# Third layer's end in one stage: last feature norm, turning of tokens, choice of expert and projections

**Profiler page.** One profiled execution on the slowest core, in us unless ns is written; L12 is line 12 of the kernel. 1 busy time (PEld: TensorE's weight loads), 2 busy tenths in 40 slices (PEclk: granted clock), 3 DMA queues, 4 the chain that ended last, 5 costly groups with the idle time before them and its releaser, 6 DMA issues.

```text
span 2136.5 us, 35770 instructions
## 1 busy us (share of the span) xinstructions
PE 1836.6 (86%) x12446; PEld 1208.7 (57%) x12446; DVE 1272.9 (60%) x4327; ACT 997.9 (47%) x2585; POOL 343.4 (16%) x582
## 2 busy tenths in 40 slices
PE   6889588988887999999998888988899845999788
PEld 5455466766664678865557666553544623953333
DVE  3787699999995456763333866250211343479886
ACT  2433477777773323334443233643443213537556
POOL 0000100000000002300000020004063044216642
PEclk9999699999996689989997568989999867979989
DMA  3000200000000000000002100021023103616662
GB/s 117 1 13 13 52 27 27 27 27 27 27 21 35 1 1 2 3 1 1 0 19 85 19 1 1 1 93 33 6 26 53 79 31 83 103 30 108 97 94 42
DMA packets 93281, 76.11 MB, mean 36 GB/s; under 512 B 22320, under 2 KB 85168, under 8 KB 92336
## 3 DMA queue, kind: packets, MB, share of 16 engines
q1 hardware_dynamic: 85424, 65.31, 13.3%
q0 software_dynamic: 7680, 8.53, 2.3%
HBM read 48.86 MB, written 23.51 MB: 34 GB/s over the span
## 4 chain that ended last, share of the span: by engine, by line
PE 57%; DVE 26%; issue 5%; DMA 4%; SPq 3%; ACT 2%; POOL 2%; another core or an unknown queue 1%; PEld 0%; DVEq 0%; PEldq 0%; ACTq 0%; POOLq 0%
PE ps L204 53%; DVE sm L225 6%; DVE wt L225 5%; DVE big L217 3%; DMA d_pt<-big 2%; PE ps L208 2%; PE ps L2531 2%; DVE big L231 1%; SPq L2618 1%; SPq L928 1%; DVE sm L231 1%; DVE big L225 1%; DVE tmp L221 1%; DVE sm L221 1%
## 5 line engine op out<-in xcount | busy, mean ns | idle before, releaser
L213 ACT ACTIVATE tmp<-ps,bi 128x512 f32<-128x512 f32 (+1 forms) x226 | 153.6, 683 | 196.1 <-PE ps L204 182.1
L204 PE MATMUL ps<-big,mw 128*128 128x512 f32 (+3 forms) x476 | 218.4, 551 | 10.0 <-DVEq L252 5.6
L213 ACT ACTIVATE sm<-sm,wt 128x1 f32<-128x1 f32 x480 | 164.9, 344 | 66.0 <-DVE sm L225 17.7
L213 ACT ACTIVATE big<-ps 128x512 f32<-128x512 f32 (+1 forms) x296 | 150.8, 557 | 81.3 <-PE ps L204 78.2
L204 PE MATMUL ps<-big,co 128*128 128x256 f32 (+1 forms) x360 | 141.7, 513 | 45.0 <-ACT big L213 24.6
L231 DVE TENSOR_REDUCE big<-ps 128x2 f32<-128x512 f32 x256 | 161.0, 671 | 22.2 <-PE ps L204 22.1
L204 PEld LDWEIGHTS ps<-ke,big 32*128 32x128 f32 (+2 forms) x1632 | 128.4, 191 | 51.2 <-ACT big L212 36.1
L204 PE MATMUL ps<-ke 48*128 48x256 bf16 (+4 forms) x638 | 126.4, 314 | 32.8 <-DVE big L217 14.2
L204 PE MATMUL ps<-ke,big 32*128 32x128 f32 (+2 forms) x1632 | 147.7, 291 | 4.8 <-DVE tmp L217 0.5
L204 PE MATMUL ps<-tmp,mw 128*128 128x512 f32 x288 | 140.6, 600 | 0.7 <-ACT tmp L212 0.7
L212 ACT ACTIVATE big<-ps 128x256 f32<-128x256 f32 (+4 forms) x244 | 90.3, 380 | 106.2 <-PE ps L204 90.2
(11 more groups left out here) (267 smaller groups left out, 3809.1 us busy)
## 6 DMA issues: line engine op xcount, KB each, us to landing
mw<-d_tab SPq DMA_DIRECT2D x32, 328.0 KB, 3.5
mw<-m SPq DMA_DIRECT2D x2, 4096.0 KB, 12.5
d_pt<-big SPq DMA_DIRECT2D x32, 192.0 KB
ke<-d_pt SPq DMA_DIRECT2D x72, 64.0 KB
big<-d_pt SPq DMA_DIRECT2D x72, 64.0 KB
mw<-d_pt SPq DMA_DIRECT2D x48, 64.0 KB
d_xs<-big SPq DMA_DIRECT2D x1, 2560.0 KB, 14.7
big<-d_xs SPq DMA_DIRECT2D x5, 512.0 KB, 6.5
```

Source lines behind the costliest of these rows:

```text
L204: return e.matmul(out, lhsT, rhs, start=start, stop=stop)
L213: return e.activation(out, in_, f, bias=0.0 if bias is None else bias, scale=scale, **kw)
```

**Timings so far.**

| what | us |
|---|---|
| median of 3 timed runs | 2138.38 (2137.63 to 2139.36) |
| the profiled run | 2138.3 |
| its span, first to last instruction | 2136.5 |
| share of the span: TensorE, VectorE, ScalarE, GpSimd busy | 86%, 60%, 47%, 16% |
| turns, logits, choice, projections, energies | 7.2, 10.3, 23.0, 43.8, 17.0 |

**Reference program.**

```
xn = _layernorm(x)                                     # over 128 features
qkv = (xn @ w_qkv.T + b_qkv)                           # 4096 x 384, then 16 heads of 8
energy = norm(q, axis=-1)                              # a key whose query has under 0.1 of the mean
mask = energy > energy.mean() * 0.1                    #   energy gets score 0
probs = softmax(q k' / sqrt(8) * mask); context = probs v
gate_logits = xn @ gate_w + gate_b                     # 8 experts
top1 = argmax(softmax(gate_logits))                    # one expert for each token
y = relu(xn @ w1[top1] + b1[top1]) @ w2[top1] + b2[top1]
```

**Modification.** The three barriers between LN3 and the projections go, so that norm, turns, choice and projections are one stage, and the stage numbers for which SyncE and GpSimd wait go down accordingly (31 to 28, 32 to 29; the scatters wait for 26 instead of 28, and as before for `t1_ix` and the last copy). On TensorE the logits come first, tile by tile behind the norm's `ln_norm`, then the turns, then the counts and prefix sums, then all query and key matmuls, then all value matmuls. ScalarE copies the first turned quad, takes the exponential, copies the other seven and goes on to queries and keys. VectorE goes from the norm through the choice to the values. The logits move to bank 6, the turns to 4 and 5, queries to 2 and 3, keys to 4 and 5, values to 6 and 7.

```diff
         def top1_pe(e):
-            logits_pe(e, W("gw3"), 8)
+            for t in range(NT):
+                e.wait_ge(ln_norm, NT * LN3.i + t + 1)
+                for k in range(4 * t, 4 * t + 4):
+                    p = mm(e, PS[:, 6, 8 * k:8 * k + 8], XN[:, 128 * k:128 * k + 128], W("gw3"))
+            p.then_inc(lg_ps, 1)
+            for k in range(8):
+                if k > 1:
+                    e.wait_ge(xt_cp, 8 + k - 1)
+                quad(e, PS[:, 4 + k % 2, :], lambda j: XN[:, 512 * k + 128 * j:512 * k + 128 * j + 128]).then_inc(xt_ps, 1)
             e.wait_ge(*t1_cnt(1))
...
+        def top1_act(e):
+            e.wait_ge(xt_ps, 8 + 1)
+            act(e, XU[:, 0:512], PS[:, 4, :], ACT.Copy).then_inc(xt_cp, 1)
+            softmax_act(e, 2, 8)
+            for k in range(1, 8):
+                e.wait_ge(xt_ps, 8 + k + 1)
+                act(e, XU[:, 512 * k:512 * k + 512], PS[:, 4 + k % 2, :], ACT.Copy).then_inc(xt_cp, 1)
...
         def qkv_pe(e):
             for t in range(NT):
                 if t > 1:
+                    e.wait_ge(*l3_qc(t - 1))
+                mm(e, PS[:, 2 + t % 2, :], W("qkv", 0, 128), XN[:, sl(t)]).then_inc(l3_q.sem, 1)
+                if t > 1:
                     e.wait_ge(*l3_kc(t - 1))
-                mm(e, PS[:, t % 2, :], W("qkv", 0, 128), XN[:, sl(t)]).then_inc(l3_q.sem, 1)
-                mm(e, PS[:, 2 + t % 2, :], W("qkv", 128, 256), XN[:, sl(t)]).then_inc(l3_k.sem, 1)
+                else:
+                    e.wait_ge(xt_cp, 8 + 7 + t)
+                mm(e, PS[:, 4 + t % 2, :], W("qkv", 128, 256), XN[:, sl(t)]).then_inc(l3_k.sem, 1)
+            for t in range(NT):
                 if t > 1:
                     e.wait_ge(*l3_vc(t - 1))
...
             ln_pe(e, LN3)
-            barrier(e, st.up())
-            xt_pe(e, 1)
-            barrier(e, st.up())
             top1_pe(e)
-            barrier(e, st.up())
             qkv_pe(e)
```

More of the change, by code:

```diff
@@ L1655, in program, with xt_pe, xt_act @@
         xt_ps, xt_cp = sems("xt_transposed xt_copied")
-        def xt_pe(e, i):
+        def xt_pe(e):
             for k in range(8):
                 if k > 1:
-                    e.wait_ge(xt_cp, 8 * i + k - 1)
+                    e.wait_ge(xt_cp, k - 1)
                 quad(e, PS[:, k % 2, :], lambda j: XN[:, 512 * k + 128 * j:512 * k + 128 * j + 128]).then_inc(xt_ps, 1)
-        def xt_act(e, i, dst):
+        def xt_act(e):
             for k in range(8):
-                e.wait_ge(xt_ps, 8 * i + k + 1)
-                act(e, dst[:, 512 * k:512 * k + 512], PS[:, k % 2, :], ACT.Copy).then_inc(xt_cp, 1)
+                e.wait_ge(xt_ps, k + 1)
+                act(e, XT[:, 512 * k:512 * k + 512], PS[:, k % 2, :], ACT.Copy).then_inc(xt_cp, 1)
         tk_in, tk_pre = sems("tk_mask tk_prefix")
@@ L2392, in qkv_act @@
                 e.wait_ge(*l3_q(t + 1))
[L2393 removed]
+                act(e, QF3[:, sl(t)], PS[:, 2 + t % 2, :], ACT.Identity, bias=B("bqkv", 0, 1)).then_inc(l3_qc.sem, 1)
                 e.wait_ge(*l3_k(t + 1))
[L2395 removed]
+                act(e, KF3[:, sl(t)], PS[:, 4 + t % 2, :], ACT.Identity, bias=B("bqkv", 1, 2)).then_inc(l3_kc.sem, 1)
         def qkv_dve(e):
@@ L2492, in e3_sp @@
             e.wait_ge(s_sx, 512)
-            e.wait_ge(stage_end, 3 * 31)
+            e.wait_ge(stage_end, 3 * 28)
             for g in range(5):
@@ L2658, in attend_pool @@
             e.wait_ge(s_wy, 80)
-            e.wait_ge(stage_end, 3 * 32)
+            e.wait_ge(stage_end, 3 * 29)
             maxparts_pool(e, gn, 0)
@@ L2905, in _ @@
             barrier(e, st.up())
-            xt_pe(e, 0)
+            xt_pe(e)
             barrier(e, st.up())
@@ L2981, in _ @@
             barrier(e, st.up())
-            xt_act(e, 0, XT)
+            xt_act(e)
             barrier(e, st.up())
@@ L3010, in _ @@
             ln_act(e, LN3)
[L3011 to L3015, removed]
+            top1_act(e)
             qkv_act(e)
@@ L3113, in _ @@
             experts_pool(e)
+            e.wait_ge(stage_end, 3 * 26)
+            top1_pool(e)
             e.wait_ge(stage_end, 3 * 28)
-            top1_pool(e)
-            e.wait_ge(stage_end, 3 * 31)
             attend_pool(e, gn)
```

7 lines of the change are left out of this document (3 added, 4 removed).

**Outcome.** Run time went down by 1.0%.

| | median us | runs | ratio to before, 95% interval |
|---|---|---|---|
| before | 2138.18 | 4, 2137.63 to 2139.36 | 1 |
| after | 2118.73 | 4, 2102.85 to 2121.57 | 0.9897 [0.9864, 0.9930] |

What follows compares the result with a forecast made beforehand. Five barriered stages bound it, with TensorE's signals held during dense scatters. An earlier burst (5.5 us) and less projection work left at its end (3.4) gain 8.9: 2138.3 - 8.9 = 2129.4, given as 2129.5; range 2107 to 2137.

Steps and rivals of the forecast that it cites:

- count's matmul: TensorE's expert count behind logits and turns: forecast near 1713.4 instead of 1718.87, 5.5 us earlier.
- lateness begins: TensorE's signals held from the end of keys or first values, 1730 to 1735, inside the scatter burst.
- work left of the projections then: Values not yet done when TensorE's signals become held: 7 to 8.5 us, with one barrier.
- release behind the burst's end: TensorE's held signals come free 4.2 us after the last scatter ends at 1764.8, at 1769.0.
- 35 us for the 7 to 8.5 us of values and one barrier: values end with the burst: Held values run at a quarter rate until 1769.0; energies (17.0) start about 1769.3, end 1786.3 instead of 1795.2.
- the 2.4 us for a slow start of queries and keys: Added to eight tiles' 13.7 us for matmuls at half clock; queries and keys done at 1732.
- rate of 0.25: Projection work passing during the hold, from before: 6.7 us of work in 26.9.
- the signs that it named itself: Count near 1713, first scatter near 1723.5, VectorE's values waits 5 to 12 us, energies starting within 2 us of 1769.
- Rival 2: Hold comes 18.5 us after the first scatter, values and some energies done: gain 14 to 22, 2116 to 2124; chance 0.07.
- the code packet: A 0.02 MB code fetch, taken as TensorE's, 0 to 3 us ahead of the first late signal, marks the hold's start.
- rival 1: No hold of TensorE's signals; scatters bound the expert stage, load near 1766: gain 31, 2107; chance 0.25.
- Rival 3: Signals late from the first scatters (1723.5), 15.9 us of projections undone: 2134.4, or up to 2145.8; chance 0.14.

Runs made afterwards that it cites:

- x3: Changed kernel with 64 more TensorE instructions (waits long met) in the third norm; 2118.97 us, 0.9904 of before.
- x4: Kernel before with 104 more TensorE instructions (waits long met) ahead of the count's matmul; 2138.03 us, 1.0004 of before.
- x2: Changed kernel with GpSimd's scatters moved behind the energies; 2128.43 us, one run.
- x7: Changed kernel with each scatter issued only when the one before has landed; 2149.78 us, 1.0027 of before.
- x9: Changed kernel with GpSimd waiting for all landings ahead of the 9th, 17th and 25th scatter; 2104.27 us, 0.9862 of before.
- x8: Changed kernel with each tile's values matmuls put back right behind its queries and keys; 2131.92 us, 0.9957 of before.
- x11: Changed kernel with GpSimd waiting for all landings ahead of the 17th scatter alone; 2105.96 us, two runs, 0.9867 of before.
- x6: Changed kernel with a square buffer and PSUM bank per energies tile, and two TensorE signals in place of eight; 2120.59 us, 0.9898 of before.
- x12: Changed kernel with eight already met GpSimd waits ahead of each scatter but the first, no landing waited for; 2120.20 us, 0.9939 of before.
- x10: Kernel before with GpSimd waiting for all landings ahead of the 9th, 17th and 25th scatter; 2118.20 us, 0.9934 of before.
- x1: The changed kernel run again as it is; 2120.61 us, 0.9913 of before.

**Why the prediction came out as it did.**

The time, 2118.73, lies in the range of 2107 to 2137 and is faster than before, which had a chance of 0.75; it is 10.8 us under the forecast of 2129.5, so the gain, forecast at 8.9 us, was more than twice that. By its steps, behind the third norm's end:

| step | forecast | measured |
|---|---|---|
| logits done | 11.6, at half clock | 13.0 (1700.23), clock 0.50 |
| count's matmul | 20.4 | 21.1 |
| first scatter; burst | 30.5; 41.3 | 30.9; 41.4 |
| queries and keys done | 39.0 | 36.0 |
| lateness begins | 37 to 42 | 41 |
| work left of the projections then | 7 to 8.5 | 2.7 |
| release behind the burst's end | 4.2 | 3.7 (1763.19, sixth sum of the energies) |
| energies end behind the burst's end | 21.5 | 13.4 |
| load | 93.3 | 85.8 |

**Right.** The logits came 1.4 us late, the count 0.8 and the first scatter 0.4: the count is earlier by 4.7 us (5.5 forecast), the first scatter 9.8 behind it (10.1), the burst the same. Queries and keys ran in the choice's shadow, as forecast; VectorE's choice ended at 36.4 (35.9). That TensorE's ends come late inside the burst, from about 41 us on and until some 4 us behind it, was right in place and in length, and so was the rest behind the load (first expert matmul 7.24 us behind it in both).

**The step that failed** is "35 us for the 7 to 8.5 us of values and one barrier: values end with the burst". Two terms ahead of it were too high: the 2.4 us for a slow start of queries and keys (by its own rows 3.78 less 1.71, 2.1) did not come, as the clock was 1.00 in their window, and they began 1.1 us behind the count, not 2.5. So values started at 36.0 and had 5 us before the first late end; three tiles, 2.7 us, were left. The forecast's own rate of 0.25 then gives 35 x 0.25 = 8.75 us of work inside the burst: the 2.7 and 6.0 of the energies' 17.0, with 11.0 left at the release, 87.0 in all. Measured: 7.2 us of energies done and 9.8 left (1763.2 to 1773.0), 85.8. So the rate about held (9.9 us of work in 35, 0.28), and what was mis-sized was the work left at the onset. Of the 7.5 us between 93.3 and 85.8 the work left explains 6.3 (93.3 to 87.0), the rate the other 1.2. By the signs that it named itself the forecast failed as well: energies were to start within 2 us of 1769, 76.0 behind the norm's end, and started at 52.3, while the burst still had 20 us to run; VectorE's waits on values were to be 5 to 12 us and were at most 3.5.

**Right in size, wrong in cause.** Rival 2 gave 2116 to 2124 with some energies done inside the burst, and that is what is seen, but not because the lateness came later: it came 10.6 us behind the first scatter where rival 2 asked for 18.5. And the mark of the onset, the code packet, was wrong (x3, x4). The Trainium skill, page "Runtime: NRT & Kernel Launch", section "Instruction fetch mechanics", says that crossing a code block is "mostly hidden". x3 and x4 fit that, as their times with 64 and 104 instructions more are not apart from those of the kernels without (0.9904 beside 0.9897 and 0.9913; 1.0004); what one crossing costs no run here measures. The prediction took that sentence as a ground for rival 1, no lateness at all; it did not follow, because the lateness comes with the scatters' density (x2, x7) and not with the fetch.

**Rival 1** exists all the same: x9 is it, by pauses. It forecast 2107 with the load at 73 and up to 4 us more for clearing beside scatters; x9 measured 0.9862 of before, which is 2109 by the forecast's 2138.3, with the load at 82.4, of which 3.7 are pauses and 5.2 the scatters beside the clearing and the fill behind it (4.99 and 2.11 instead of 0.96 each).

**Rival 3** did not come in the changed kernel; x8 comes near it, with all values between the keys: load at 96.9 instead of 85.8.

x9 and x11 have the lowest ratios here, 0.9862 [0.9839, 0.9885] and 0.9867 [0.9841, 0.9893], beside 0.9897 [0.9864, 0.9930] of the changed kernel. They and it were timed beside different runs of before, and the intervals overlap, so some 7 us between them are likely, not sure. The marks point the same way: the first expert matmul is 87.3 us behind the norm in x9 and 84.9 in x11, against 93.0.

**What to carry to other kernels.**

Work that is moved beside a dense run of GpSimd's indirect transfers is not hidden there by its busy time: read who waits for TensorE inside such a run, and leave as little of that as you can for it (x8 against the changed kernel, 11 us; fewer signals for the same work gained nothing in x6), or break the run by a wait for its landings (three waits, 3.7 us, gained 0.66% on the kernel before, 14 us). When a wait has no releaser in the profile, take the suspected neighbour away and look at the same windows again before a mark that merely stands beside it, here the code packet, is given a mechanism. And when a rate is carried over from one kernel to another, work out anew how much work is left when it sets in: that, not the rate, decided 6.3 of 7.5 us. All of this stands on recorded runs (next section).

**What the runs showed of the hardware.**

**TensorE's ends in a dense burst.** With scatters one each 1.26 us the first end to come late was due 10.1 us (after) and 18.5 us (before) behind the first; up to 20.38 us of waiting for matmuls long done (x8); one tile each 5.6 us (after, x5); freed at a wait for the landing of all scatters under way (x11) or 1 to 5 us behind the last one. With one scatter each 2.66 us there was none. What lies between TensorE and its readers that fills up, and why a pause frees it in x9 and only partly in x10, stay open; that GpSimd reads its own list ahead until it is full, as in x12, is a lead and no more.

**What the traces lose there.** Each run here was recorded, and the lateness may belong to the recording. A scatter's landing gives 16 signals; of the 512 the traces of x2 and x7, without lateness, hold all (the scatters of x2 are as dense, but stand beside little other work), that of the changed kernel 108, of before 172, of x12 116. The losses set in at the third scatter of the changed kernel and the seventh of before, ahead of the first late end in each, and in x9 they are over from the 19th scatter on. So records are lost where ends come late. That would fit a path for records that fills up, holds the engines back and lets one through each 0.70 us; no run without records is here, so whether the lateness and the gain exist without them is not shown.

**A scatter beside VectorE.** Beside the clearing pass over 4096 elements a scatter took 5.12 us (x7) and 4.99 (x9), beside the 1280-element product 2.18 (after), beside a fill of 2048 elements 2.11 (x9) and 2.97 (x2), and 0.95 to 0.99 else. In each case it ended 0.8 to 0.9 us behind the end of VectorE's pass, as if it had stood still until then; in x9 this cost the load 5.2 us. The values' copies, which have one input in PSUM, left the scatters beside them at 0.96 (x7, x9). The Trainium skill, page "SBUF — State Buffer", section "SBUF: two separate sides", says that VectorE and GpSimd share a pair of ports, which a VectorE operation with two inputs in SBUF holds for its whole length against a GpSimd operation that reads SBUF. The clearing and the product have two such inputs and their rows agree, if the scatter's reading of its places counts; the fill has no input, and its row is not explained by this. That the product is a two-port operation, as the prediction took it, no row here shows.

**The clock in stretches that no edit touches.** Windows, columns as in the earlier trace rows, of the stage ahead of the third norm in before and after, and of the attention at the end in after and x9:

```profile
1602.70:1666.70 64.00, 61.46 (x160) 28.34 (x160) 16.61 (x24) 21.99 (x32) 16.24 (x11) 0.97 0.25 44
```

```profile
1596.20:1658.50 62.30, 59.84 (x160) 27.69 (x160) 16.59 (x24) 21.98 (x32) 17.02 (x11) 1.00 0.26 47
...
1867.80:2112.90 245.10, 209.30 (x2176) 84.95 (x2176) 203.94 (x385) 144.13 (x273) 115.86 (x254) 0.90 0.48 78
```

```profile
1866.00:2096.80 230.80, 204.14 (x2176) 83.57 (x2176) 202.37 (x385) 143.18 (x273) 115.43 (x254) 0.93 0.47 83
```

The same 2176 matmuls took 245.10 us at a granted clock of 0.90 and 230.80 at 0.93; over the fourteen traces this stretch took 229.6 to 246.8. The granted clock is not all of it, as x1, at 0.88, took 241.60. So a single execution of this kernel tells nothing under some 17 us, and the marks behind the third norm's end tell what the times alone could not.
